# The third feed-forward stage: one-hot rows spread over the partitions, the transposed input masked, eight experts accumulated feature by token

## The edit

The selection moves in front of the matmuls. The one-hot rows, transposed, are spread over all 128 partitions by a bf16 matmul with a selector per expert; VectorE multiplies the transposed input by that mask; and the eight experts' f32 matmuls of 512 columns add up in one PSUM bank, with features on the partitions and the bias added by a bf16 matmul. ScalarE applies ReLU, TensorE transposes the result back, and VectorE adds it to x. The logits' bias is also added by a matmul, the sum of exponentials comes from ScalarE's accumulator, and GpSimd builds the constants before the stage. The diff below leaves out most of the removed lines, which are in the listing above.

```diff
+RING2 = 4
 ...
+        be2, berest2, bemask2 = ar([3 * E2, P]), ar([3 * E2, P]), ar([3 * E2, 3])
+        bepart2 = [ar([3 * E2, P], BF16) for _ in range(3)]
+        bg2, bgrest2 = ar([3, P]), ar([3, P])
+        bgpart2 = [ar([3, P], BF16) for _ in range(3)]
+        bias2 = ar([3, CB, P], BF16)
+        select2 = ar([E2, E2, P], BF16)
 ...
-        lg2, top2, idx2, idf2 = ar([P, CB, P]), ar([P, CB, 8]), ar([P, CB, 8], U32), ar([P, CB])
-        ex2, ps2, pg2 = ar([P, CB, P]), ar([P, CB]), ar([P, CB])
-        oh2 = [ar([P, CB, E2]) for _ in range(2)]
-        ohT2 = ar([E2, W])
-        acc2 = ar([P, CB, P])
+        top2, nmx2, idx2, idf2 = ar([P, CB, 8]), ar([P, CB]), ar([P, CB, 8], U32), ar([P, CB])
+        ex2, ps2, pg2 = ar([P, CB, P]), ar([P, CB]), ar([P, 2, CB])
+        oh2 = ar([P, CB, 3 * E2])
+        ohT2 = ar([3 * E2, W], BF16)
+        xnT2 = [xnT, ar([P, W])]
+        xm2 = ar([P, RING2, W])
+        yT2 = ar([P, W])
 ...
+            parts(be2, berest2, bepart2, lambda i: bemask2[:, i:i + 1])
+            pl.tensor_tensor(bepart2[0][:, :], bepart2[0][:, :], bepart2[2][:, :], ALU.add).then_inc(sem("F2_constants"), 1)
+            parts(bg2, bgrest2, bgpart2, lambda i: ident[0:3, i:i + 1])
+            like = [3, CB, P]
+            pl.tensor_tensor(bias2[:, :, :], bgpart2[0][:, :].unsqueeze(1).to_broadcast(like), bgpart2[2][:, :].unsqueeze(1).to_broadcast(like),
+                             ALU.add).then_inc(sem("F2_constants"), 1)
+            pl.tensor_copy(select2[:, :, :], ident16[0:E2, 0:E2].unsqueeze(2).to_broadcast([E2, E2, P])).then_inc(sem("F2_constants"), 1)
 ...
+            def chunk_T(c):
+                pe.wait_ge(s_xn, c + (1 + XN0["F2"]))
+                for j in range(CB):
+                    last = nc.tensor.transpose(bank[0][:, j * P:j * P + P], xn[:, j, :], ident[:, :])
+                last.then_inc(sem("F2_xT"), 1)
             def logits(c, p):
                 pe.wait_ge(sem("F2_xnT"), c + 1)
+                pe.wait_ge(sem("F2_exp"), c + 1)
+                nc.tensor.matmul(bank[1][:, :], ones3[:, :], bias2[:, :, :].rearrange("p j f -> p (j f)"), start=True, stop=False)
                 for j in range(CB):
+                    last = nc.tensor.matmul(bank[1][:, j * P:j * P + P], xnT2[p][:, j * P:j * P + P], wg2[:, :], start=False, stop=(j == CB - 1))
                 last.then_inc(sem("F2_logits"), 1)
+            def chosen(c):
                 pe.wait_ge(sem("F2_onehot"), c + 1)
                 for j in range(CB):
+                    last = nc.tensor.transpose(bank[0][0:3 * E2, j * P:j * P + P], oh2[:, j, :], ident[:, :])
                 last.then_inc(sem("F2_ohT_full"), 1)
+            def spread(c, e):
+                pe.wait_ge(sem("F2_masked"), c * E2 + (e + 1))
+                nc.tensor.matmul(bank[2 + e % RING2][:, :], select2[:, e, :], ohT2[0:E2, :], start=True, stop=True).then_inc(sem("F2_spread"), 1)
             def bias(c):
+                pe.wait_ge(sem("F2_relu"), c + 1)
+                nc.tensor.matmul(bank[6][:, :], bepart2[0][:, :], ohT2[:, :], start=True, stop=False).then_inc(sem("F2_bias"), 1)
+            def expert(c, e):
+                pe.wait_ge(sem("F2_masked"), c * E2 + (e + 1 + RING2))
+                nc.tensor.matmul(bank[6][:, :], we2[:, e * P:e * P + P], xm2[:, e % RING2, :], start=False, stop=(e == E2 - 1))\
+                    .then_inc(sem("F2_up"), 1)
+            def back(c):
+                pe.wait_ge(sem("F2_relu"), c + 2)
                 pe.wait_ge(s_xdone, c + (NC * STAGE["F2"] + 1))
                 for j in range(CB):
+                    last = nc.tensor.transpose(bank[7][:, j * P:j * P + P], yT2[:, j * P:j * P + P], ident[:, :])
+                last.then_inc(sem("F2_y"), 1)
+            def f2(c, p, more, first=False):
+                pe.wait_ge(sem("F2_ohT"), c + 1)
+                for e in range(RING2):
+                    spread(c, e)
+                if not first:
+                    back(c - 1)
+                bias(c)
+                for e in range(E2):
+                    expert(c, e)
+                    if e + RING2 < E2:
+                        spread(c, e + RING2)
+                    if e == 0 and more:
+                        chunk_T(c + 1)
+                    if e == 1 and more:
+                        logits(c + 1, 1 - p)
+                    if e == 5 and more:
+                        chosen(c + 1)
+            pe.wait_ge(sem("F2_constants"), 3)
+            chunk_T(0)
             logits(0, 0)
+            chosen(0)
+            f2(0, 0, True, True)
             with pe.Fori(0, NC // 2 - 1) as i:
                 for p in range(2):
+                    f2(i * 2 + (p + 1), 1 - p, True)
+            f2(NC - 1, 1, False)
+            back(NC - 1)
 ...
+            def chosen_T(c, first):
                 act.wait_ge(sem("F2_ohT_full"), c + 1)
+                if not first:
+                    act.wait_ge(sem("F2_spread"), c * E2)
+                    act.wait_ge(sem("F2_bias"), c)
+                copy(ohT2[:, :], bank[0][0:3 * E2, :]).then_inc(sem("F2_ohT"), 1)
+            def exponentials(c):
+                act.wait_ge(sem("F2_onehot"), c + 1)
+                for j in range(CB):
+                    last = nc.scalar.activation(ex2[:, j, :], bank[1][:, j * P:j * P + P], ACT.Exp, bias=nmx2[:, j:j + 1], accum_out=ps2[:, j:j + 1])
+                last.then_inc(sem("F2_exp"), 1)
+            def activated(c, first):
+                act.wait_ge(sem("F2_up"), c * E2 + (E2 + RING2))
+                if not first:
+                    act.wait_ge(sem("F2_y"), c)
+                nc.scalar.activation(yT2[:, :], bank[6][:, :], ACT.Relu).then_inc(sem("F2_relu"), 1)
+            def f2(c, p, more, first=False):
+                exponentials(c)
+                if more:
+                    chunk_T(c + 1, 1 - p)
+                    chosen_T(c + 1, False)
+                activated(c, first)
 ...
+            def normalised(c):
+                dve.wait_ge(s_rstd, c + (1 + VAR0["F2"]))
+                if not isinstance(c, int) or c:
+                    dve.wait_ge(sem("F2_xT"), c)
+                for j in range(CB):
+                    last = v.tensor_scalar(xn[:, j, :], xc(c)[:, j, :], mv[:, j, 0:1], rstd[:, j:j + 1], ALU.subtract, ALU.mult)
+                last.then_inc(s_xn, 1)
+            def choose(c, first):
                 dve.wait_ge(sem("F2_logits"), c + 1)
+                if not first:
+                    dve.wait_ge(sem("F2_exp"), c + 1)
+                    dve.wait_ge(sem("F2_ohT_full"), c)
                 dve.sem_inc(s_held, 1)
                 for j in range(CB):
+                    last = v.max(top2[:, j, :], bank[1][:, j * P:j * P + P])
                 step.held(last, s_held)
+                v.tensor_scalar(nmx2[:, :].unsqueeze(2), top2[:, :, 0:1], -1.0, None, ALU.mult)
+                for j in range(CB):
+                    last = v.max_index(idx2[:, j, :], top2[:, j, :], bank[1][:, j * P:j * P + P])
+                step(last)
+                step(v.tensor_single_scalar(idx2[:, :, 0:1], idx2[:, :, 0:1], E2 - 1, ALU.bitwise_and))
+                step(v.tensor_copy(idf2[:, :].unsqueeze(2), idx2[:, :, 0:1]))
+                like = [P, CB, 3, E2]
+                v.tensor_tensor(oh2[:, :, :].rearrange("p j (r e) -> p j r e", r=3), iota8[:, 0:E2].unsqueeze(1).unsqueeze(1).to_broadcast(like),
+                                idf2[:, :].unsqueeze(2).unsqueeze(3).to_broadcast(like), ALU.is_equal).then_inc(sem("F2_onehot"), 1)
+            def masked(c, p, e):
+                dve.wait_ge(sem("F2_spread"), c * E2 + (e + 1))
+                dve.wait_ge(sem("F2_up"), c * E2 + (e + 1))
+                dve.sem_inc(s_held, 1)
+                v.tensor_tensor(xm2[:, e % RING2, :], bank[2 + e % RING2][:, :], xnT2[p][:, :], ALU.mult).then_inc(sem("F2_masked"), 1)
+            def probability(c, p):
+                dve.wait_ge(sem("F2_exp"), c + 2)
+                step(v.reciprocal(pg2[:, p, :], ps2[:, :]))
+                step(v.tensor_scalar(pg2[:, p, :], pg2[:, p, :], gates[:, 6:7], None, ALU.mult))
+            def residual2(c, p):
+                dve.wait_ge(sem("F2_y"), c + 1)
+                dve.sem_inc(s_held, 1)
+                for j in range(CB):
+                    last = v.scalar_tensor_tensor(xc(c)[:, j, :], bank[7][:, j * P:j * P + P], pg2[:, p, j:j + 1], xc(c)[:, j, :], ALU.mult, ALU.add)
+                last.then_inc(s_xdone, 1)
+            def f2(c, p, more, ahead, first=False):
+                for e in range(RING2):
+                    masked(c, p, e)
+                if not first:
+                    residual2(c - 1, 1 - p)
+                masked(c, p, 4)
+                probability(c, p)
                 if ahead:
+                    norm_stats(xc(c + 2))
+                masked(c, p, 5)
+                if more:
+                    choose(c + 1, False)
+                masked(c, p, 6)
                 if ahead:
                     norm_var("F2")
```

(127 more changed lines are left out.)

## The program it belongs to

```python
def _L2_ffn_ref(x, Wg, bg, We, be):          # E = 8 experts, D = 128
    probs = jax.nn.softmax(x @ Wg + bg, axis=-1)      # 128 classes
    idx = jnp.argmax(probs, axis=-1)
    p = jnp.take_along_axis(probs, idx[..., None], axis=-1)[..., 0]
    e_idx = idx % We.shape[0]
    h = jax.nn.relu(jnp.einsum('bsd,edf->besf', x, We) + be[None, :, None, :])
    onehot = jax.nn.one_hot(e_idx, We.shape[0], dtype=x.dtype)
    out = jnp.einsum('besf,bse->bsf', h, onehot) * p[..., None]
    return out
...
x = x + jnp.tanh(g_ffn[2]) * _L2_ffn_ref(_layernorm(x, axis=-1), L2_ffn_Wg, L2_ffn_bg, L2_ffn_We, L2_ffn_be)
```

## The kernel as it stood

| | us |
|---|---|
| median of 3 runs | 1831.0 |
| lowest, highest | 1829.07, 1831.48 |
| the profiled execution's own time | 1832.43 |
| its span in the trace | 1830.7 |

### One profiled run, no edit

How to read it: one execution, slowest core, us unless ns; L and a number is a source line. 1 busy time by engine, 2 the same in 40 slices (tenths; PEclk the granted TensorE clock), 3 DMA queues, 4 the chain that set the end, 5 groups by cost and what they waited for, 6 DMA issues and landing times.

```text
span 1830.7 us, 35879 instructions
## 1 busy us (share of the span) xinstructions
PE 1450.8 (79%) x9876; PEld 1052.0 (57%) x9876; DVE 1272.6 (70%) x4124; ACT 1008.4 (55%) x2884; POOL 515.1 (28%) x518
## 2 busy tenths in 40 slices
PE   3777777888658887777669998999998409999995
PEld 3545554566443344533225666666666409999995
DVE  2788887788775556789955677667767455666665
ACT  2678777433224454310127777777776326777772
POOL 4443354222110100100000022332233334555451
PEclk9889989899879998888889999999999759999998
DMA  8000039600069950000000000000000232222226
GB/s 185 9 7 6 12 54 160 81 0 1 23 101 160 162 78 18 29 1 0 0 0 7 7 22 17 25 30 20 12 25 25 108 150 63 64 66 67 64 66 230
DMA packets 143806, 98.55 MB, mean 54 GB/s; under 512 B 20621, under 2 KB 132897, under 8 KB 142537
## 3 DMA queue, kind: packets, MB, share of 16 engines
q1 hardware_dynamic: 134984, 80.27, 23.4%
q0 software_dynamic: 8704, 16.87, 2.8%
HBM read 43.22 MB, written 54.93 MB: 54 GB/s over the span
## 4 chain that ended last, share of the span: by engine, by line
PE 37%; issue 34%; DVE 14%; ACT 8%; POOL 3%; DMA 2%; SPq 1%; DVEq 1%; ACTq 0%; POOLq 0%
PE bank L1233 6%; PE bank L1241 6%; PE bank L884 5%; PE bank L933 3%; ACT att L1397 3%; PE bank L900 3%; ACT arena L1274 2%; PE bank L920 2%; PE bank L910 2%; DVE nm L1704 2%; POOL dispatched_rows L660 2%; PE bank L888 2%; PE bank L812 1%; DVE att L1705 1%; DVE tmp L1982 1%
## 5 line engine op out<-in xcount | busy, mean ns | idle before, releaser
L1274 ACT ACTIVATE arena<-bank 128x512 f32<-128x512 f32 (+6 forms) x448 | 254.0, 598 | 73.2 <-PE bank L812 15.7
L543 POOL TENSOR_TENSOR rstd<-ve,mhalf 128x4 f32<-128x4 f32 x64 | 67.0, 1047 | 590.0 <-DVE ve L1685 590.0
L1397 ACT ACTIVATE att<-bank,arena 128x128 f32<-128x128 f32 x512 | 181.4, 376 | 80.5 <-DVE arena L1848 78.7
L1619 ACT ACTIVATE att<-bank,arena 128x128 f32<-128x128 f32 x576 | 164.6, 371 | 73.5 <-PE bank L1233 73.3
L660 POOL DMA_INDIRECT dispatched_rows<-arena x128 | 132.5, 1035 | 209.1 <-DVE arena L1766 152.4
L711 POOL DMA_INDIRECT expert_outputs<-arena x144 | 144.7, 1005 | 145.4 <-DVE arena L2304 120.4
L1274 ACT ACTIVATE xnT<-bank 128x128 f32<-128x128 f32 (+1 forms) x180 | 63.5, 353 | 178.4 <-PE bank L732 132.7
L1241 PE MATMUL bank<-arena,att 128*128 128x128 f32 x1152 | 153.3, 276 | 1.7 <-ACT att L1619 0.5
L1233 PE MATMUL bank<-xnT,arena 128*128 128x128 f32 x1152 | 154.1, 277 | 0.2 <-ACT xnT L1274 0.2
L1241 PEld LDWEIGHTS bank<-arena,att 128*128 128x128 f32 x1152 | 140.3, 192 | 3.8 <-ACT att L1619 3.8
L1233 PEld LDWEIGHTS bank<-xnT,arena 128*128 128x128 f32 x1152 | 141.7, 194 | 0.6 <-ACT xnT L1274 0.6
(11 more groups left out here) (328 smaller groups left out, 3294.8 us busy)
## 6 DMA issues: line engine op xcount, KB each, us to landing
dispatched_rows<-padf SPq DMA_DIRECT2D x16, 2128.5 KB, 35.7
arena<-dispatched_rows SPq DMA_DIRECT2D x144, 64.5 KB
cxT<-in_ctx SPq DMA_DIRECT2D x32, 256.0 KB, 2.8
arena<-in_L_ffn_w SPq DMA_DIRECT2D x8, 1024.0 KB, 13.4
arena<-expert_outputs SPq DMA_DIRECT2D x8, 1024.0 KB, 12.9
expert_outputs<-arena POOLq DMA_INDIRECT x144
dispatched_rows<-arena POOLq DMA_INDIRECT x128
out_x<-x SPq DMA_DIRECT2D x8, 256.0 KB, 5.0
```

The source lines that it names most:

```text
L1274: copy = lambda o, i: nc.scalar.activation(o, i, ACT.Copy)
L1397: last = nc.scalar.activation(ex3_of(w, side)[:, i, :], bank[side][:, i * P:i * P + P], ACT.Exp, bias=nm3[:, w % 2, h:h + 1], accum_out=su ...
L1619: last = nc.scalar.activation(h3[:, s % 2, k * P:k * P + P], bank[s % 2][:, k * P:k * P + P], ACT.Gelu, bias=b1c3[:, s % 4, k:k + 1])
```

## Forecast, written ahead of the run

In F2 the prediction took VectorE to set the pace before and TensorE after, at 14 us a chunk. Saving 4.2 us eight times, 33.6 us, less some 2 us for first chunk and drain, gave 1799 us, range 1787 to 1813.

## Measured

The edit saved 2.2% of the run time.

The changed kernel takes 1790.9 us (median of 8 runs, 1790.05 to 1792.87) against 1831.1 us of the kernel before (8 runs, 1829.07 to 1833.51): ratio 0.978, 95% interval 0.977 to 0.979. It is 40 us faster. The profiled execution took 1788.3 us.

What follows compares the result with a forecast made beforehand.

Steps and rivals of the forecast that it cites:

- VectorE sets the pace before: In F2 before the change, VectorE sets the pace at about 18.2 us a chunk, with TensorE waiting for banks.
- A chunk of 18.2 us, and 4.2 us saved eight times: F2's chunk takes 18.2 us before and 14 us after, giving back 4.2 us eight times, 33.6 us.
- The selection and the helper passes both count: Per F2 chunk, VectorE loses 8.8 us of selecting and five passes, 3.2 us, and gains eight masks, 5.5 us.
- TensorE becomes the pace, VectorE close behind: After the change, TensorE needs 13.5 to 14.5 us an F2 chunk and VectorE 12.5 to 13.5.
- TensorE's 0.99 us a product: Eight f32 products of 512 columns in an F2 chunk, 0.99 us each, take TensorE 7.9 us.
- Two microseconds lost at the start and the drain: F2's longer first chunk and its drain through ReLU, back-transposes and residual cost some 2 us.
- GpSimd's constants hidden behind the attention: GpSimd's constants should fit behind the attention's last chunks; no size was given.
- The way to a slower end, spread, mask and product one at a time at 21 us a chunk: F2's chain served singly, about 2.1 us an expert, 21 us a chunk, 1853 us; chance of slower 0.03.

## Review

### Why the prediction was right, and which terms were off

The main cause of the outcome: in this stage VectorE had been the pace, busy 17.7 us of a full chunk's 19.3, and the change took 6.2 us of that work away, until TensorE, with 13.1 us a chunk, set it. In the traces the eight chunks of the stage went from 144.2 to 106.9 us and the stage's start from 17.0 to 14.3 us, together 40.0 us; the measured times differ by 40.2 (1831.1 to 1790.9). The forecast was 1799 us, 1787 to 1813.

**VectorE sets the pace before: right, and shown.** With only three 0.69 us passes a chunk taken from VectorE, and the experts' products and the selection left as they were, the kernel took 1817.0 us, 15.3 less; three passes in eight chunks are 16.6 us, and a small negation was added. The granted clock in that run stayed at 0.87 (0.84 before), so the clock was not what held the kernel before.

**A chunk of 18.2 us, and 4.2 us saved eight times: mis-sized, in part made up for.** The forecast put the last selecting instruction about 10 us into its chunk. It stands 4.9 us in (918.4 to 923.3 us), as the last chunk prepares no other, so a full chunk took 19.3 us and not 18.2. A full chunk saved 6.2 us, two more than forecast; but the first saved 4.0, the seventh 3.9, and the last grew by 1.6 (11.56 to 13.13). The eight together saved 37.3 us against the 33.6 forecast; that this sum came near is partly luck.

**The selection and the helper passes both count: right.** The forecast took 3.3 us a chunk from the selection (8.8 us of selecting less 5.5 us of masks) and about 3.2 from helper passes. With the three passes over the logits put back into the changed kernel it took 1800.0 us, still 32 below before. The masks took 0.684 us each, as forecast, but four in a row take 2.48, so one more costs 0.60 ((2.48 - 0.684) / 3), and eight about 4.8 us and not 5.5.

**TensorE becomes the pace, VectorE close behind: right, and shown.** When VectorE's 0.53 us wait for the inverse deviation was taken away, the chunk stayed at 13.1 us and VectorE waited 0.92 us for TensorE, so VectorE's own chunk is about 12.2 us, 12.7 with that wait, as the 12.5 to 13.5 forecast. When each of the eight spreading matmuls was issued twice, the chunk grew to 14.7 us where the clock was full.

**TensorE's 0.99 us a product: mis-sized, and nearly made up for by a term left out.** The forecast added 7.9 us of products, 2.5 to 3.9 of bf16 matmuls and some 3 of the rest to 13.5 to 14.5 us. The step for a product divided by two the 1.98 us of a group of two products. A group's length ends with the drain of its last product, which the next matmul does not wait for (the group of 842.72 us ends at 844.70 by the records, the next matmul starts at 844.54). In the changed kernel two products take 1.98 us and four take 3.70, so one more costs 0.86. Eight are 6.9 us and not 7.9. The spreading matmuls were mis-sized the same way: one alone is 0.385 us, four in a row 1.03, so one more is 0.215, and ten are about 2.2 us, below the 2.5 to 3.9 forecast. The pauses of 0.1 to 0.2 us when TensorE goes from one kind of matmul to another, some 1.4 us a chunk, were not in the sum and gave most of it back: counted from the start of one kind to the start of the next, the products take 7.75 us of a chunk, the ten bf16 matmuls 2.8, transposes and logits 2.55. That the products' 7.9 us came so near is luck. The chunk came to 13.1 us in the steady stretch, 13.4 in the mean, and not 14.

The Trainium skill, page "TensorE: Matmul & The Clock Gate", section "Step-by-step: what each phase is for", says that a single isolated matmul cannot hide its drain while a stream of them costs about its columns each. The trace agrees: 0.385 us alone, 0.215 for one more.

**Two microseconds lost at the start and the drain: wrong sign at the start, right at the end.** The last chunk with its drain did grow, by 1.6 us, but the stage's start became 2.7 us shorter. Before, the first selection at 785.8 us stood behind two f32 products at half clock; after, the first mask at 779.8 us needs one bf16 matmul. But the kernel before with only the logits' three passes taken from VectorE had a start of 14.0 us with the f32 products still in front, so which part of the change gave the 2.7 us was not told apart. The start's 2.7 us gained instead of 2 lost, and 37.3 us instead of 33.6 from the eight chunks, are the 8 us between 1799 and 1790.9.

**GpSimd's constants hidden behind the attention: right.** In the changed kernel the last constant and GpSimd's next work are:

```profile
763.59 1.03 POOL L670 COPY arena<-ident 8x1024 bf16<-8x1024 bf16 x1
...
767.42 1.03 POOL L553 TENSOR_TENSOR rstd<-ve,mhalf 128x4 f32<-128x4 f32 x1 [2.81 <-DVE ve L1754]
```

It was idle for 2.8 us before the stage asked for it.

**The way to a slower end, spread, mask and product one at a time at 21 us a chunk: did not occur.** The ring of four banks kept the products without a gap (0.1 us of idle before 128 records).

### What to carry to other kernels

Where one engine is busy nearly all of a stage's time, price a change by what leaves that engine, and stop where the next engine's own sum begins; here the work of VectorE fell by 6.2 us in a full chunk and the chunk by as much, until TensorE's 13.1 us. Price the full chunks and the ends of a stage apart: the mean of all eight fell by only 4.7 us. Take the cost of a pipelined matmul from the difference of two group lengths and not from one length divided. A stage that TensorE now sets at the full clock has two ways to lose: more work is paid nearly in full, and a change of what the matmuls are can also cost the clock.

### What the hardware showed beside that

TensorE's granted clock did not follow its busy share in these runs. With eight f32 products and eight 8-row spreading matmuls a chunk it was 1.00 at 39.94 of 40 us busy. With the products in bf16 it was 0.63 at 34.89 us busy. With bf16 products and 24 spreading matmuls it was 0.50, the 1.2 GHz level, at 39.95 us busy in the same 40 us of the stage (0.57 later), and there a spreading matmul cost double. So about five microseconds of TensorE's work taken out of each chunk left the time at 1790.7 us (VectorE alone would have let 0.3 us a chunk through), and useless matmuls put in made it 1841.2 us, slower than before the change. What in the work decides the clock was not told apart.

The page "TensorE: Matmul & The Clock Gate" of the Trainium skill, section "Wait — 56ns, not 53.3ns?", gives 215.7 and 426.7 ns from start to start for 512 columns at the two levels. The trace agrees: from one alone (0.385 and 0.60 us) and four in a row, (1.03 - 0.385) / 3 = 0.215 us and (1.88 - 0.60) / 3 = 0.427 us.

Writing the masks as bf16 made them no faster: 0.684 us each with f32 and with bf16 output, both reading f32 from PSUM. The maximum and its index took 283 and 291 ns from PSUM against 277 and 284 from SBUF, so dropping the copy of the logits cost almost nothing.
